# A slot map that carries one signed row number, and gates applied to the returned rows

## What was changed

The map carries one value per slot: the row number, positive for a first choice and negative for a second. Row, second-choice flag and padding are read from its sign and magnitude. The gates stay in token order in f32 (`gate2`); the evictions of a block no longer multiply, and the rows that come back are multiplied by them, the first choice's on VectorE, the second's on GpSimd.

```diff
-                dve.memset(second[:, 0:16], 0.0)
-                dve.memset(second[:, 16:32], float(P + NTOK)).then_inc(kcol_set, 1)
+                dve.tensor_scalar(row_id[:, 16:32], row_id[:, 16:32], -1.0, None, ALU.mult).then_inc(kcol_set, 1)
...
-                link(dve.tensor_reduce(gate2, c32(prod), AX_X, ALU.add))
-                link(dve.tensor_copy(gate2h, gate2))
-                link(dve.tensor_tensor(gate_rest, gate2, gate2h, ALU.subtract))
-                dve.tensor_scalar(gate2l, gate_rest, 2048.0, None, ALU.mult)
+                dve.tensor_reduce(gate2, c32(prod), AX_X, ALU.add).then_inc(gate2_rdy, 1)
+                dve.wait_ge(gate2_rdy, 1)
...
-                for v, a in enumerate((row_id, gate2h, gate2l, second)):
-                    dve.tensor_tensor(OBX[:, v, :, :], OB, a.unsqueeze(1).broadcast_to(shape), ALU.mult)
+                dve.tensor_tensor(OBX, OB, row_id.unsqueeze(1).broadcast_to(shape), ALU.mult)
...
                 for c in range(32):
-                    mm = pe.matmul(bank(7)[:, 0:4 * NBLK], OR[:, :, c], OBX[:, :, :, c].rearrange("p v b -> p (v b)"),
+                    mm = pe.matmul(bank(7)[:, 0:NBLK], OR[:, :, c], OBX[:, :, c],
                                    start=(c == 0), stop=(c == 31))
...
-                link(dve.tensor_scalar(pad_row, bank(7)[:, 0:NBLK], 0.0, own_row, ALU.is_equal, ALU.mult))
-                dve.scalar_tensor_tensor(row_i, pad_row, float(P - 1), bank(7)[:, 0:NBLK], ALU.add, ALU.add).then_inc(row_rdy, 1)
-                link(dve.tensor_copy(gate, bank(7)[:, NBLK:2 * NBLK]))
-                dve.scalar_tensor_tensor(gate, bank(7)[:, 2 * NBLK:3 * NBLK], 1.0 / 2048, gate, ALU.mult,
-                                         ALU.add).then_inc(gate_rdy, 1)
+                link(dve.tensor_copy(signed_row, bank(7)[:, 0:NBLK]))
+                dve.tensor_scalar(pad_row, signed_row, 0.0, own_row, ALU.is_equal, ALU.mult)
+                link(dve.scalar_tensor_tensor(abs_row, signed_row, -1.0, signed_row, ALU.mult, ALU.max))
+                dve.scalar_tensor_tensor(row_i, pad_row, float(P - 1), abs_row, ALU.add, ALU.add).then_inc(row_rdy, 1)
+                dve.tensor_scalar(second, signed_row, 0.0, float(P + NTOK), ALU.is_lt, ALU.mult)
...
-                    act.mul(ys[u4], bank(6 + u4 % 2)[:, 0:C], gate[:, bass.ds(b, 1)]).then_inc(ys_hi, 1)
+                    act.copy(ys[u4], bank(6 + u4 % 2)[:, 0:C]).then_inc(ys_hi, 1)
...
-                    dve.scalar_tensor_tensor(ys[u4], bank(6 + u4 % 2)[:, C:2 * C], gate[:, bass.ds(b, 1)], ys[u4],
-                                             ALU.mult, ALU.add).then_inc(ys_rdy, 1)
+                    dve.tensor_tensor(ys[u4], bank(6 + u4 % 2)[:, C:2 * C], ys[u4], ALU.add).then_inc(ys_rdy, 1)
...
+            pool.wait_ge(gate2_rdy, 1)
+            for q in range(4):
+                cols = slice(4 * q, 4 * q + 4)
+                pool.wait_ge(ld_back[q], 32)
+                g2 = gate2[:, NT + 4 * q:NT + 4 * q + 4].unsqueeze(2).broadcast_to([P, 4, C])
+                pool.tensor_tensor(back[1][:, cols, :], back[1][:, cols, :], g2, ALU.mult).then_inc(back_gated, 1)
...
                 for q in range(4):
                     cols = slice(4 * q, 4 * q + 4)
                     dve.wait_ge(ld_back[q], 32)
+                    g1 = gate2[:, 4 * q:4 * q + 4].unsqueeze(2).broadcast_to([P, 4, C])
+                    link(dve.tensor_tensor(back[0][:, cols, :], back[0][:, cols, :], g1, ALU.mult))
                     dve.tensor_tensor(X[:, cols, :], X[:, cols, :], back[0][:, cols, :], ALU.add).then_inc(first_in, 1)
                     dve.wait_ge(first_in, q + 1)
+                    dve.wait_ge(back_gated, q + 1)
                     dve.tensor_tensor(X[:, cols, :], X[:, cols, :], back[1][:, cols, :], ALU.add).then_inc(sum_rdy, 1)
```

More of the change, by code:

```diff
@@ L153, in build @@
         prod = at(114 * K, 256)
-        slot, gate2, gate_rest = [at(115 * K + 128 * n, 32) for n in range(3)]
+        slot, gate2 = [at(115 * K + 128 * n, 32) for n in range(2)]
         slot_i, blk_i, pos_i = [at(116 * K + 128 * n, 32).bitcast(I32) for n in range(3)]
-        gate2h, gate2l, blk_h, pos_h = [at(116 * K + 384 + 64 * n, 32, F16) for n in range(4)]
-        OBX = at(117 * K, 32 * 4 * NBLK, F16).rearrange("p (v b c) -> p v b c", v=4, b=NBLK)
+        blk_h, pos_h = [at(116 * K + 384 + 64 * n, 32, F16) for n in range(2)]
+        OBX = at(117 * K, 32 * NBLK, F16).rearrange("p (b c) -> p b c", b=NBLK)
         OB = at(96 * K, 32 * NBLK, F16).rearrange("p (b c) -> p b c", b=NBLK)
@@ L167, in build @@
         row_i = at(138 * K + 512, NBLK).bitcast(I32)
-        gate = at(138 * K + 768, NBLK)
-        pad_row = at(139 * K, NBLK)
-        second = at(99 * K, 32, F16)
+        signed_row = at(138 * K + 768, NBLK)
+        pad_row, abs_row = at(139 * K, NBLK), at(139 * K + 256, NBLK)
+        second = at(139 * K + 512, NBLK)
         dst_i = at(99 * K + 128, NBLK).bitcast(I32)
@@ L245, in build @@
         dst_rdy, kcol_set, ld_back, sum_rdy = sem("dst_ready"), sem("kcol_set"), [sem(f"ld_back{n}") for n in range(4)], sem("sum_ready")
-        first_in = sem("first_in")
-        pick_rdy, rank_rdy, exp_rdy, map_in, map_rdy, row_rdy, gate_rdy, tp_rdy, xb_rdy = [sem(n) for n in (
-            "picks_ready", "ranks_ready", "experts_ready", "map_in", "map_ready", "rows_ready", "gate_ready",
+        first_in, gate2_rdy, back_gated = sem("first_in"), sem("gate2_ready"), sem("back_gated")
+        pick_rdy, rank_rdy, exp_rdy, map_in, map_rdy, row_rdy, tp_rdy, xb_rdy = [sem(n) for n in (
+            "picks_ready", "ranks_ready", "experts_ready", "map_in", "map_ready", "rows_ready",
             "tp_ready", "xb_ready")]
@@ L1052, in ffn1 @@
                 act.activation(scratch[:], scratch[:], ACT.Silu)
-                act.wait_ge(gate_rdy, 1)
                 for b in range(8):
@@ L1413, in ffn1 @@
                 dve.wait_ge(ld_rt, 48)
-                dve.memset(picked[:, 8 * NT:], 0.0)
-                dve.memset(second[:, 0:16], 0.0)
-                dve.memset(second[:, 16:32], float(P + NTOK)).then_inc(kcol_set, 1)
-                dve.wait_ge(kcol_set, 1)
+                dve.memset(picked[:, 8 * NT:], 0.0).then_inc(kcol_set, 1)
+                dve.tensor_scalar(row_id[:, 16:32], row_id[:, 16:32], -1.0, None, ALU.mult).then_inc(kcol_set, 1)
+                dve.wait_ge(kcol_set, 2)
                 list(top_two(1, bank(7)))
@@ L1461, in ffn1 @@
                 dve.wait_ge(map_rdy, 1)
-                link(dve.tensor_scalar(pad_row, bank(7)[:, 0:NBLK], 0.0, own_row, ALU.is_equal, ALU.mult))
-                dve.scalar_tensor_tensor(row_i, pad_row, float(P - 1), bank(7)[:, 0:NBLK], ALU.add, ALU.add).then_inc(row_rdy, 1)
-                link(dve.tensor_copy(gate, bank(7)[:, NBLK:2 * NBLK]))
-                dve.scalar_tensor_tensor(gate, bank(7)[:, 2 * NBLK:3 * NBLK], 1.0 / 2048, gate, ALU.mult,
-                                         ALU.add).then_inc(gate_rdy, 1)
+                link(dve.tensor_copy(signed_row, bank(7)[:, 0:NBLK]))
[3 more added lines that the diff above has]
+                dve.tensor_scalar(second, signed_row, 0.0, float(P + NTOK), ALU.is_lt, ALU.mult)
+                odd_cols = signed_row[:, 0:NBLK - 1].rearrange("p (b t) -> p b t", t=2)[:, :, 1]
+                link(dve.tensor_scalar(pad_odd, odd_cols, 0.0, float(P + NTOK), ALU.is_equal, ALU.mult))
                 dve.wait_ge(row_rdy, 1)
-                link(dve.tensor_tensor(dst_f, bank(7)[:, 3 * NBLK:4 * NBLK], row_i, ALU.add))
-                odd_cols = bank(7)[:, 0:NBLK - 1].rearrange("p (b t) -> p b t", t=2)[:, :, 1]
-                link(dve.tensor_scalar(pad_odd, odd_cols, 0.0, float(P + NTOK), ALU.is_equal, ALU.mult))
+                link(dve.tensor_tensor(dst_f, second, row_i, ALU.add))
                 odd_dst = dst_f[:, 0:NBLK - 1].rearrange("p (b t) -> p b t", t=2)[:, :, 1]
```

## What the kernel has to compute

```python
def _L1_ffn_ref(x, router_w, w1, w2, w3):
    N_EXPERTS = 8
    TOP_K = 2
    B, T, C = x.shape
    flat = x.reshape(-1, C)
    logits = flat @ router_w.T
    probs = jax.nn.softmax(logits, axis=-1)
    topk_probs, topk_idx = jax.lax.top_k(probs, TOP_K)
    topk_probs = topk_probs / (jnp.sum(topk_probs, axis=-1, keepdims=True) + 1e-09)
    onehot = jax.nn.one_hot(topk_idx, N_EXPERTS, dtype=flat.dtype)
    gates = jnp.einsum('nk,nke->ne', topk_probs, onehot)
    h1 = jnp.einsum('nc,ehc->neh', flat, w1)
    h3 = jnp.einsum('nc,ehc->neh', flat, w3)
    h = jax.nn.silu(h1) * h3
    y = jnp.einsum('neh,ech->nec', h, w2)
    out = jnp.einsum('ne,nec->nc', gates, y)
    return out.reshape(B, T, C)
...
t = t + _L1_ffn_ref(_ln_t(t), L1_ffn_router_w, L1_ffn_w1, L1_ffn_w2, L1_ffn_w3)
```

## Baseline

| what | value |
|---|---|
| time, median of 3 (lowest to highest) | 427.5 us (427.38 to 427.75) |
| span of the profiled execution, first to last instruction | 423.1 us |
| mean granted TensorE clock over the span | 0.851 |
| busy: TensorE, VectorE, ScalarE, GpSimd | 71%, 67%, 52%, 40% |
| map matmuls (L804) on the chain that ended last | 2.1% of the span |
| granted clock, 279.00 to 288.10 us and 288.10 to 293.00 us | 0.50, 0.50 |
| granted clock, 293.00 to 408.00 us (block loop) | 0.98 |
| TensorE busy, 293.00 to 408.00 us | 108.69 of 115.00 us |
| row numbers: L1463, L1464 (start, duration) | 288.11 us, 0.26 us; 288.40 us, 0.19 us |
| first gather (L1132) starts | 288.89 us |
| GpSimd TENSOR_TENSOR 128x1024 f32 (L1091) | 2910 ns |
| last scatter (L1144) issued | 411.68 us |
| loads back issued (L415, 8 of them) | 413.84 us, 3.65 us in all |
| first add of the rows that came back (L1525) starts | 416.84 us |

### Profiler output for the unedited kernel

How to read it: one execution, slowest core, us unless ns; L and a number is a source line. 1 busy time by engine, 2 the same in 40 slices (tenths; PEclk the granted TensorE clock), 3 DMA queues, 4 the chain that set the end, 5 groups by cost and what they waited for, 6 DMA issues and landing times.

```text
span 423.1 us, 13743 instructions
## 1 busy us (share of the span) xinstructions
PE 301.0 (71%) x5349; PEld 202.8 (48%) x5349; DVE 283.7 (67%) x590; ACT 218.6 (52%) x426; POOL 169.6 (40%) x128
## 2 busy tenths in 40 slices
PE   0369979989647699762857804165999999999950
PEld 0356657455434122212757703133777777777740
DVE  2873955599985535759240397952888888887853
ACT  3646627667434577535552436000767676676740
POOL 5200082267210456499200040005366666666540
PEclk9999989999955599995559976555999999999985
DMA  4105649340034799400002502001011111111004
GB/s 148 46 4 121 139 149 193 114 152 5 5 115 159 273 398 412 159 2 0 2 2 66 220 0 99 0 0 32 25 35 36 39 33 37 33 39 32 32 14 152
DMA packets 31178, 37.20 MB, mean 88 GB/s; under 512 B 20964, under 2 KB 23524, under 8 KB 29716
## 3 DMA queue, kind: packets, MB, share of 16 engines
q1 hardware_dynamic: 28628, 32.55, 23.6%
q0 software_dynamic: 2496, 3.84, 3.0%
HBM read 29.33 MB, written 7.14 MB: 86 GB/s over the span
## 4 chain that ended last, share of the span: by engine, by line
PE 35%; DVE 12%; issue 4%; ACT 2%; DMA 2%; POOL 1%; SPq 1%; DVEq 0%; POOLq 0%; ACTq 0%
PE ps L836 16%; PE ps L848 5%; PE ps L747 2%; PE ps L804 2%; PE ps L760 2%; DVE arena L1167 1%; PE ps L849 1%; DVE arena L1186 1%; PE ps L821 1%; ACT arena L1004 1%; PE ps L438 1%; PE ps L731 1%; PE ps L780 1%; PE ps L722 1%; DVE arena L1449 1%
## 5 line engine op out<-in xcount | busy, mean ns | idle before, releaser
L836 PE MATMUL ps<-arena 128*128 128x128 f16 x936 | 74.6, 226 | 5.1 <-DVE arena L1505 2.8
L1043 ACT ACTIVATE arena<-ps 128x384 f32<-128x384 f32 x78 | 38.2, 490 | 66.4 <-PE ps L836 66.4
L836 PEld LDWEIGHTS ps<-arena 128*128 x936 | 54.5, 99 | 19.5 <-issue 12.4
L1132 POOL DMA_INDIRECT arena<-rows_x,arena x39 | 38.0, 973 | 52.8 <-DVE arena L1464 40.6
L1505 DVE TENSOR_TENSOR arena<-ps,arena 128x384 f32<-128x384 f32 x78 | 43.5, 558 | 20.1 <-ACT arena L1043 15.8
L1144 POOL DMA_INDIRECT parts<-arena x39 | 38.4, 984 | 35.2 <-DVE arena L1492 32.8
L1091 POOL TENSOR_TENSOR arena<-arena 128x1024 f32<-128x1024 f32 x8 | 23.1, 2910 | 55.9 <-DMA arena<-c_dram 55.9
L1488 DVE TENSOR_TENSOR arena<-arena 128x384 f16<-128x384 f32 x78 | 42.8, 549 | 0.1
L1112 POOL TENSOR_TENSOR arena<-arena 64x768 f16<-64x768 f32 x16 | 26.3, 1641 | 39.6 <-ACT arena L972 39.6
L848 PE MATMUL ps<-arena 128*128 x234 | 38.2, 228 | 2.0 <-DVE arena L1492 1.6
L1028 ACT CAST arena<-arena 128x384 f16<-128x384 f32 x78 | 39.2, 503 | 0.0
(11 more groups left out here) (207 smaller groups left out, 623.9 us busy)
## 6 DMA issues: line engine op xcount, KB each, us to landing
arena<-in_wc SPq DMA_DIRECT2D x8, 1024.0 KB, 8.0
arena<-in_w SPq DMA_DIRECT2D x16, 384.0 KB, 5.6
c_dram<-arena SPq DMA_DIRECT2D x32, 128.0 KB, 2.8
arena<-c_dram SPq DMA_DIRECT2D x16, 256.0 KB, 4.6
arena<-in_w SPq DMA_DIRECT2D x1, 1536.0 KB, 8.6
arena<-in_numbers SPq DMA_DIRECT2D x1, 1024.0 KB, 9.6
rows_x<-arena SPq DMA_DIRECT2D x1, 1024.0 KB, 3.9
arena<-parts SPq DMA_DIRECT2D x8, 128.0 KB, 2.5
```

The lines of the kernel that those rows point to most:

```text
L836: mm = pe.matmul(bank(2 * w + half)[:, c * P:(c + 1) * P], wt.rearrange("p a n -> p (a n)"), xb[b % 2][:, i * P:(i + 1) * P], start=(i == ...
L1043: act.activation(s32[half], bank(half)[:, 0:HALF], ACT.Silu).then_inc(s_rdy, 1)
L1132: pool.indirect_dma_start(xg[b % 4], None, rows_x, bass.IndirectOffsetOnAxis(ap=row_i[:, b:b + 1], axis=0)).then_inc(gathered[b % 4], 16)
```

## On the chip

New time over old: 0.984, so faster.

The changed kernel took 419.9 us (median of 4 runs, 416.2 to 421.2) against 427.4 us (426.1 to 427.8) beside it: a ratio of 0.984, 95% interval 0.980 to 0.988. A second comparison of the same two kernels, made later on one chip, gave 424.0 us (8 runs) against 427.8 us (13 runs): 0.991, interval 0.987 to 0.995. The kernel is faster in both, by less than 2%.

The account below looks back on a forecast made before the run. The prediction took one serial chain from the second feed-forward's top-two choice to its first block as what shortens the kernel: 427.5 - 2.7 - 5.2 + 0.35 + 1.4 = 421.3 us, put at 421.6 for the clock, range 419.6 to 423.8.

Parts of the forecast that it names:

- Map matmuls: 32 TensorE matmuls summing the slot map, from 156 to 39 streamed columns: 9.05 to 3.8 us, 5.2 us saved (4.3 to 6.8).
- VectorE's part of the map: Before the map matmuls: gate split removed, 0.5 us, and three of four map multiplications removed, 2.2 us.
- Row numbers: On the chain before the row numbers: a copy and one more dependent operation, 0.3 to 0.4 us added.
- Block loop: The loop over blocks, bound by TensorE; its two changed evictions keep their sizes, so no change.
- TensorE's clock might rise later in the loop: A shorter map may put the full clock later in the block loop; forecast raised from 421.3 to 421.6 us.
- The end: Returned rows: VectorE's four quarters of 1.36 us end near 422.3 us instead of 420.83, 1.4 us later.
- a third operation of VectorE in each quarter: On the returned rows: three operations of about 0.45 us per quarter in place of two; 1.4 us later.
- the two engines holding each other up: VectorE and GpSimd on the returned rows: named as the exception to GpSimd's work hiding, with no size given.
- GpSimd's half: GpSimd's work on the returned rows, 0.75 us for 256 columns, hides beside VectorE's unless the engines hold each other up.

## Review

### Why the prediction came near, and which of its steps were mis-sized

The forecast was 421.6 us, range 419.6 to 423.8: a shorter chain between the second router's logits and the first block, a small cost at the end. Measured were 419.9 us against 427.4 at first and 424.0 us against 427.8 later. Set against 427.5 us, the range allowed a gain of 3.7 to 7.9 us; the measured gains of 3.8 and 7.5 us lie near its two ends. The direction and the mechanism of the gain held. The forecast gain of 5.9 us was too large by some 1.5 to 2 us: the traces show 3.9 to 4.4 us from the logits on. That it came so near owes something to luck, as two errors partly cancelled: the matmuls saved 1.0 us more than forecast, and the end cost 2.6 to 3.1 us more.

**Main cause: 117 fewer columns in each of 32 matmuls on a serial chain.** The 32 matmuls that sum the slot map took 9.05 us before and 2.82 us after, with VectorE idle behind them for 7.2 us before and 1.0 us after. With only the 156 streamed columns put back the kernel took 427.5 us against 426.4 us for the one before, so the gain was gone, and the matmuls took 9.09 us.

- *Map matmuls, 5.2 us saved by forecast.* 6.2 us measured. The forecast took 120 ns for a matmul of 39 columns, between 71 (the stream alone) and 149 ns, which it called load and stream added up. That was a slip: 149 ns is the load alone, and with a quarter of the other 134 ns for the stream the sum is 182 ns. It was 88 ns: a load is shown at 151 ns, but 32 of them fill only 2.6 us. The bounds of 4.3 to 6.8 us held the result; with the slip put right the lower one would have been 3.2 us.
- *VectorE's part of the map, 2.7 us saved by forecast* (three of four multiplications and the split of the gates in two f16 parts). 2.63 us measured: from the logits to the first map matmul it took 16.44 us in place of 19.07. Three such multiplications put back into the changed kernel lengthened that stretch by 2.1 us.
- *Row numbers, 0.35 us more by forecast* (a copy and one more dependent operation). From the first read of the sums to the first gather it took 1.11 us instead of 0.78: 0.33 us.
- *Block loop, no change by forecast.* From the first hidden product to the last scatter 118.53 us before, 118.74 and 118.64 us after. The forecast had added 0.3 us because TensorE's clock might rise later in the loop once the map is shorter. It did: TensorE's clock stood at 0.50, its 1.2 GHz level, in the map and in the first 5.7 and 4.1 us of the loop (two traces), where it had been 3.6 us before. The second group of 24 hidden products took 2.73 us in the first of these traces instead of 1.97 us. But the loop as a whole was only 0.1 to 0.2 us longer.
- *The end, 1.4 us more by forecast: the step that failed.* From the last scatter to the last instruction it took 15.4 and 15.9 us instead of 11.4, 4.0 to 4.5 us more. With the multiplications of the returned rows left out on both engines it took 11.5 us again (417.6 us in time against 426.4 for the kernel before). Three parts make it up, less 0.3 and 0.5 us by which the first operation on the returned rows started sooner:
  - a third operation of VectorE in each quarter, as forecast: 1.4 us. With GpSimd's multiplications alone left out VectorE's stretch was 5.4 us, against 3.99 us before (417.9 us in time against 426.4);
  - the two engines holding each other up, 1.1 us: with GpSimd's multiplications the stretch was 6.6 and 6.5 us, and VectorE's operations took as much as 0.87 us in place of 0.42. The forecast named this as a condition and priced it at nothing;
  - DRAIN, the instruction that closes GpSimd's program: 1.7 and 2.5 us. The forecast didn't have it at all; it let GpSimd's half hide beside VectorE's.

The drain is the finding. It ends 6.44 to 6.46 us after the end of GpSimd's last operation. In the kernel before, that operation was the last scatter, and the drain ran unseen behind the load back, the adds and the store. With GpSimd's multiplications its last operation ends 7.7 and 8.2 us after the last scatter does, SyncE's work only 2.3 and 2.1 us later than before, and the drain ends the kernel. A separate run shows it by itself: one MEMSET of 0.10 us by GpSimd, added to the kernel before at 419.9 us, moved the end of the span from 423.1 to 426.7 us (430.8 us against 427.8 us in time), with VectorE and SyncE ending their work as before.

*The size of the first measured difference, 7.5 us,* is more than the change is worth by the traces, and in part luck. The changed kernel's first trace was 4.3 us shorter ahead of the logits, in code that is the same; its second one was 3.0 us longer there than the kernel before. Only one of the first four runs has a trace, so that the other three had some of the same luck is not shown. An estimate speaks for it: their spans of 417.5, 418.7 and 419.3 us, less the 158.9 us or so from the logits on, put their logits at 258.6 to 260.4 us, where the eight later runs come out at 259.6 to 265.3 us in the same way. The second comparison, with 8 and 13 runs, gave 3.8 us (2.2 to 5.6 by its interval).

### What to carry to other kernels

Where one engine waits for another on a serial chain, count the columns that are streamed there and ask which of them the next step needs. When work is moved to an engine that had finished, look at what closes its program and how long that takes: the others may hide it by only a few microseconds. Had VectorE done GpSimd's four multiplications here too, 16 operations of 0.45 us would have taken 7.2 us; with 4.8 us ahead of them and 2.2 us behind that is 14.2 us from the last scatter to the end, against 15.4 and 15.9 (an estimate from these traces; no run tried it). Before a small measured gain is put down to a change, compare the stretches ahead of it in the traces; here they vary by more than the gain.

### What the runs showed of the hardware

- GpSimd's closing DRAIN ends 6.44 to 6.46 us after the end of its last operation in all eight traces, whether that was an indirect DMA, a TENSOR_TENSOR or a MEMSET. The drain at the start of the kernel, before any DMA of GpSimd, took 0.17 us. Whether its DMAs make the closing one long was not tried, so the cause of its length stays open.
- At the clock's 1.2 GHz level (granted 0.50 in the map, before and after) 117 more columns cost 195 ns a matmul (283 less 88), 1.67 ns a column, two clocks of 0.83 ns and not one. The moving columns, the ones streamed through TensorE, lie 64 bytes apart here. The Trainium skill, SBUF — State Buffer, section "Door 1: The DMA port swizzle", states that SBUF is read by lines of 16 bytes and that each access to a new line pays a penalty; the number agrees with that, but no run had the columns packed, so the cause isn't shown.
- The same code ahead of the logits took 255.7 to 262.9 us in eight traces, and the two ends are two traces of one and the same kernel. They part at few places: the same instructions of VectorE lie 0.9 us apart at 27 us, 3.1 at 42, 4.7 at 63, still 5.0 at 121 and at 156, 5.2 at 208 and 7.2 at 235. From 27 to 45 us the granted clock was 1.00 in both, so it is not the clock there. TensorE stands idle in these places with no wait that the profile shows (`issue`). Summed up to the logits such stops of its matmuls came to 6.2 us in the shortest trace, 11.2 us in the longest and 7.4 to 9.2 us in the six others. What they wait for, and why it varies, stays open. This is one of them, the same instruction in the two traces, the first and then the second of the changed kernel:

```profile
30.67 0.49 PE L492 MATMUL ps<-arena 64*32 64x128 f32 x17 [0.27 <-issue]
```

```profile
33.75 0.49 PE L492 MATMUL ps<-arena 64*32 64x128 f32 x17 [1.48 <-issue]
```
